# A third chunk of 334 columns, longer groups of tiled products, and another order of the work

## What was changed

The third chunk is computed in 334 columns (1101 - 768 = 333, made even). Tiled products are issued in groups of four (mixing), of four and five (attention) and of four, four and three (experts), where they were issued in pairs, with a last one alone where the count is odd. The mixing ring has 6 slots of 512 where it had 5. The same memory serves as 8 slots of 384 for attention, which used 4. The expert ring has 3 slots for silu and the product in place and 6 for the weighted product; it had 2, 2 and 4. The memory for this comes from `region` (3840 to 3264 columns), so that some loads of the set-up and `qk` use other places, and some waits go with them. The order of the steps and the offsets between the sides are new.

```diff
+WIDTH = [CW, CW, (T - 2 * CW + 1) // 2 * 2]
...
-        region = sb("region", [P, 3840])
+        region = sb("region", [P, 3264])
...
-        ring = sb("ring", [P, 5, HALF])
+        ring = sb("ring", [P, 6, HALF])
+        ring_a = ring[:, :, :].rearrange("p a b -> p (a b)").rearrange("p (a b) -> p a b", b=CW)
...
-        ring_y = sb("ring_y", [P, 8, CW])
-        hid = ring_y[:, 4:8, :]
+        ring_y = sb("ring_y", [P, 9, CW])
+        hid = ring_y[:, 3:9, :]
...
             off = max(0, (jt - 3 * c) * P)
-            return off, min(off, CW - 256)
+            return off, min(off, WIDTH[c] - 256)
...
-                    if s == 1:
+                    if s == 3:
                         banks.fill(XO, y_cols, upto(y_cols, c + 1))
-                    if s % 2:
+                    if s % 4 == 3:
 
                         pe.wait_ge(gated, upto(gated, m + 1))
-                        for i in (s - 1, s):
+                        for i in range(s - 3, s + 1):
...
-                    if jt % 2 or jt == NT - 1:
+                    if jt in (3, NT - 1):
 
                         pe.wait_ge(at_exp, upto(at_exp, n - 1))
-                        for i in ((jt - 1, jt) if jt % 2 else (jt,)):
+                        for i in range(0 if jt == 3 else 4, jt + 1):
                             h, key = i % 2, KEYS[i]
-                            pe.matmul(PS[C * h:C * h + C, XO, 0:CW], xv[0:key, i, :],
-                                      ring[0:key, (NT * c + i) % 4, 0:CW], start=(i == h), stop=(i >= NT - 2))\
+                            pe.matmul(PS[C * h:C * h + C, XO, 0:WIDTH[c]], xv[0:key, i, :],
+                                      ring_a[0:key, (NT * c + i) % 8, 0:WIDTH[c]], start=(i == h), stop=(i >= NT - 2))\
                                 .then_inc(av_part, 1)
...
-                        m = pe.matmul(PS[:, k, o:CW], kT[:, g, tile(jt)], qT[:, p, c * CW + o:(c + 1) * CW],
+                        m = pe.matmul(PS[:, k, o:WIDTH[c]], kT[:, g, tile(jt)], qT[:, p, c * CW + o:c * CW + WIDTH[c]],
                                       start=True, stop=True)
...
-                    both(pe, PS[0:GW[g], k, 0:CW], (w1_s[:, 0, gs], w1_s[:, 1, gs]), fc).then_inc(e_sum, 1)
+                    both(pe, PS[0:GW[g], k, 0:wide], (w1_s[:, 0, gs], w1_s[:, 1, gs]), fc).then_inc(e_sum, 1)
...
-                    if g % 2 or g == NG - 1:
+                    if g % 4 == 3 or g == NG - 1:
 
                         pe.wait_ge(e_hid, upto(e_hid, v + 1))
-                        for i in ((g - 1, g) if g % 2 else (g,)):
+                        for i in range(g // 4 * 4, g + 1):
                             h = i % 2
-                            pe.matmul(PS[C * h:C * h + C, YO, 0:CW], w2_s[0:GW[i], i, :],
-                                      hid[0:GW[i], (NG * c + i) % 4, :], start=(i == h), stop=(i >= NG - 2))\
+                            pe.matmul(PS[C * h:C * h + C, YO, 0:WIDTH[c]], w2_s[0:GW[i], i, :],
+                                      hid[0:GW[i], (NG * c + i) % 6, 0:WIDTH[c]], start=(i == h), stop=(i >= NG - 2))\
                                 .then_inc(e_part, 1)
...
-                    if n >= 4:
-
-                        act.wait_ge(av_part, upto(av_part, n - 3))
-                        act.wait_ge(at_added, upto(at_added, added(n - 4)))
+                    if n >= 8:
+
+                        act.wait_ge(av_part, upto(av_part, n - 7))
+                        act.wait_ge(at_added, upto(at_added, added(n - 8)))
...
-                    if u >= 2:
-                        act.wait_ge(e_mul, upto(e_mul, u - 1))
-                    act.activation(ring_y[0:GW[g], u % 2, :], PS[0:GW[g], k, 0:CW], ACT.Silu).then_inc(e_silu, 1)
+                    if u >= 3:
+                        act.wait_ge(e_hid, upto(e_hid, u - 2))
+                    act.activation(ring_y[0:GW[g], u % 3, 0:wide], PS[0:GW[g], k, 0:wide], ACT.Silu).then_inc(e_silu, 1)
...
-                    if u >= 2:
-
-                        dve.wait_ge(e_hid, upto(e_hid, u - 1))
-                    dve.tensor_tensor(ring_y[0:gw, 2 + u % 2, :], PS[0:gw, k, 0:CW], ring_y[0:gw, u % 2, :], ALU.mult)\
+                    dve.tensor_tensor(ring_y[0:gw, u % 3, 0:wide], PS[0:gw, k, 0:wide], ring_y[0:gw, u % 3, 0:wide], ALU.mult)\
                         .then_inc(e_mul, 1)
...
         TURNS_OF_A_BATCH = (
-            "u4 w1 u2 w2 u2 x1 u2 w2 u1 v1 u1 v2 w1 u1 v1 x1 w1 v1 w1 u3 v1 u5 v1 u1 w1 v1 w1 x1 u1 w1 v1 x1 "
...
+            "u1 v1 w1 u1 w1 u2 x1 u1 x1 u1 w1 u1 w1 x1 u1 w2 u11 v1 u1 w1 u1 v1 u1 w1 u1 x1 u2 x1 w1 x1 u1 x2 "
...
-        BEHIND = {"x": 0, "u": 43, "y": 77, "v": 82, "w": 68}
+        BEHIND = {"x": 0, "u": 41, "y": 77, "v": 75, "w": 63}
```

More of the change, by code:

```diff
@@ L137, in early_fusion_kernel @@
         hn_u = second.take(P, 6, C)
-        qk = second.take(P, 6, 96)
         rotated = Region(region, 2112)
@@ L144, in early_fusion_kernel @@
         hi_lo_u = sb("hi_lo_u", [P, 6, 2, C])
+        qk = hi_lo_u[:, :, :, :].rearrange("p t a c -> p (t a c)")[:, 0:6 * 96].rearrange("p (t n) -> p t n", t=6)
         hT = sb("hT", [P, 6 * P], FR)
@@ L416, in early_fusion_kernel @@
         p_down = sem("p_down")
+        p_slots = sem("p_slots")
         p_ch = sem("p_ch")
@@ L425, in early_fusion_kernel @@
         wstage = [ring_flat[:, NG * P * i:NG * P * (i + 1)].rearrange("p (g h c) -> p g h c", g=NG, h=2) for i in range(2)]
-        w2stage = region[0:C, 2112:2112 + FH]
-        attn_f = region[0:C, 2112 + T_IMG:2112 + T_IMG + P]
-        tok_f = region[0:C, 2112 + T_IMG + P:2112 + T_IMG + P + 384]
+        w2stage = gates_flat[0:C, 0:FH]
+        attn_f = wp[0:C, :, :].rearrange("p t n -> p (t n)")[:, 0:P]
+        tok_f = xv[0:C, :, :].rearrange("p t c -> p (t c)")[:, 0:384]
         flat_Y = Y[:, :, :].rearrange("p t c -> p (t c)")
@@ L484, in first_loads @@
                     sp.dma_start(dst[0:GW[-1], NG - 1, h, :], rows[(NG - 1) * P:FH, :]).then_inc(loaded, 16)
-            sp.wait_ge(p_gt, 2 * NTI)
+            sp.wait_ge(p_gt, 12)
             sp.dma_start(w2stage.rearrange("c (e k) -> c e k", e=NE), w2.rearrange("e c k -> c e k")).then_inc(p_w2_in, 16)
@@ L612, in setup_tensor @@
             pe.wait_ge(p_down, 2)
+            pe.wait_ge(p_slots, 1)
             yield "ready"
@@ L669, in setup_vector @@
             yield "down"
+            dve.wait_ge(p_slots, 1)
             yield "ready"
@@ L673, in setup_pool @@
             for name in S_NAMES:
[L674 to L678, removed]
+                if name == "ready":
+                    pool.wait_ge(p_down_T, 2)
+                    pool.memset(qp[:, :, :, :, 48:64], 0.0).then_inc(p_slots, 1)
                 yield name
@@ L742, in mix_tensor @@
                         pe.wait_ge(v_out, upto(v_out, 4))
-                    if s == 1:
+                    if s == 3:
                         banks.fill(XO, y_cols, upto(y_cols, c + 1))
-                    if s % 2:
+                    if s % 4 == 3:
                         pe.wait_ge(gated, upto(gated, m + 1))
-                        for i in (s - 1, s):
+                        for i in range(s - 3, s + 1):
                             h = i % 2
-                            pe.matmul(PS[C * h:C * h + C, XO, :], vt[:, i, :], ring[:, (NTI * c + i) % 5, :],
+                            pe.matmul(PS[C * h:C * h + C, XO, :], vt[:, i, :], ring[:, (NTI * c + i) % 6, :],
                                       start=(i == h), stop=(i >= NTI - 2)).then_inc(mixed, 1)
@@ L817, in mix_tensor @@
                     banks.fill(k, at_exp, upto(at_exp, n + 1))
-                    both(pe, PS[:, k, 0:CW], (ka[:, tile(jt)], xb[:, tile(jt)]),
-                         (qa[:, cols(c)], qb[:, cols(c)])).then_inc(at_sum, 1)
+                    own = slice(c * CW, c * CW + WIDTH[c])
+                    both(pe, PS[:, k, 0:WIDTH[c]], (ka[:, tile(jt)], xb[:, tile(jt)]),
+                         (qa[:, own], qb[:, own])).then_inc(at_sum, 1)
                 if n >= 2:
                     c, jt = (n - 2) // NT, (n - 2) % NT
-                    if jt == 1:
+                    if jt == 3:
                         banks.fill(XO, av_copy, upto(av_copy, c + 1))
-                    if jt % 2 or jt == NT - 1:
+                    if jt in (3, NT - 1):
                         pe.wait_ge(at_exp, upto(at_exp, n - 1))
-                        for i in ((jt - 1, jt) if jt % 2 else (jt,)):
+                        for i in range(0 if jt == 3 else 4, jt + 1):
                             h, key = i % 2, KEYS[i]
-                            pe.matmul(PS[C * h:C * h + C, XO, 0:CW], xv[0:key, i, :],
-                                      ring[0:key, (NT * c + i) % 4, 0:CW], start=(i == h), stop=(i >= NT - 2))\
+                            pe.matmul(PS[C * h:C * h + C, XO, 0:WIDTH[c]], xv[0:key, i, :],
+                                      ring_a[0:key, (NT * c + i) % 8, 0:WIDTH[c]], start=(i == h), stop=(i >= NT - 2))\
```

(75 more changed lines are left out.)

## The program it belongs to

```python
# mixing, 1024 tokens
scores   = einsum('btd,bsd->bts', x @ Wq + bq, x @ Wk + bk)
retained = einsum('bts,bsd->btd', d_gamma * scores, x @ Wv + bv)
y = retained @ Wo + bo;  h = where(y >= 0, y, prelu_a * y)
h = concatenate([h, txt], axis=1)                       # 1101 tokens
# attention over layernorm(h), one head of 64
h = h + softmax(q @ k.T * d**-0.5) @ xn
# block over layernorm(h): 4 query heads, 2 key heads of 16
x = x + (softmax(causal(q @ k.T / sqrt(16))) @ v) @ wo.T
weights = top-2 of softmax(rmsnorm(x) @ router_w.T), 8 experts of 170
out = sum_e weights[e] * ((silu(f @ w1[e].T) * (f @ w3[e].T)) @ w2[e].T)
```

## Where the time went without the edit

| | before |
|---|---|
| median of 3 runs | 1502.39 us |
| the profiled execution, its own time | 1504.19 us |
| its span in the trace | 1502.5 us |
| TensorE busy | 1410.3 us (94%) |
| VectorE busy | 1045.4 us (70%) |
| ScalarE busy | 864.1 us (58%) |
| GpSimd busy | 814.2 us (54%) |
| mean granted TensorE clock | 0.984 |

### One profiled run, no edit

One profiled execution on the slowest core, in us unless ns is written; L12 is line 12 of the kernel. 1 busy time (PEld: TensorE's weight loads), 2 busy tenths in 40 slices (PEclk: granted clock), 3 DMA queues, 4 the chain that ended last, 5 costly groups with the idle time before them and its releaser, 6 DMA issues.

```text
span 1502.5 us, 24147 instructions
## 1 busy us (share of the span) xinstructions
PE 1410.3 (94%) x8419; PEld 965.7 (64%) x8419; DVE 1045.4 (70%) x2138; ACT 864.1 (58%) x1720; POOL 814.2 (54%) x817
## 2 busy tenths in 40 slices
PE   5686999999999999999999999999999999998888
PEld 4355666676757666676667767676666767566555
DVE  2535865886759866787758868588668877588254
ACT  3333365755657465664657555674656646673665
POOL 2543536765286634865377642956357642773145
PEclk9898999999999999999999999999999999999999
DMA  6000000000000000000000000000000000000000
GB/s 176 10 1 8 1 1 1 8 1 8 1 1 9 1 9 1 8 2 1 9 1 8 1 9 1 2 8 1 8 2 9 0 9 1 1 1 1 8 1 9
DMA packets 28489, 12.73 MB, mean 8 GB/s; under 512 B 26272, under 2 KB 27312, under 8 KB 28368
## 3 DMA queue, kind: packets, MB, share of 16 engines
q1 hardware_dynamic: 27216, 6.99, 2.2%
q10 hardware_dynamic: 1152, 4.19, 0.8%
HBM read 8.92 MB, written 2.25 MB: 7 GB/s over the span
## 4 chain that ended last, share of the span: by engine, by line
PE 75%; POOL 10%; DVE 8%; ACT 3%; issue 3%; SPq 1%; DMA 0%; POOLq 0%; ACTq 0%; DVEq 0%
PE PS L689 16%; PE PS L690 13%; PE PS L1390 6%; PE PS L1478 6%; PE PS L1336 6%; PE PS L684 6%; PE PS L1374 6%; PE PS L829 4%; PE PS L750 4%; POOL ring_y L1897 3%; POOL region L1286 3%; PE PS L1467 2%; DVE nmp_y L1633 2%; POOL st_u L1258 1%; PE PS L1492 1%
## 5 line engine op out<-in xcount | busy, mean ns | idle before, releaser
L1897 POOL TENSOR_TENSOR ring_y<-ring_y 128x384 f32<-128x384 f32 x264 | 279.2, 1071 | 176.8 <-DVE ring_y L1843 173.4
L1528 ACT ACTIVATE ring_y<-PS 128x768 f32<-128x768 f32 (+3 forms) x288 | 191.4, 705 | 97.1 <-PE PS L1374 95.3
L1271 POOL TENSOR_TENSOR ring<-ring,gT 128x512 f32<-128x512 f32 x128 | 163.7, 1296 | 92.3 <-ACT ring L904 92.2
L1633 DVE TENSOR_REDUCE nmp_y<-PS 128x2 f32<-128x736 f32 (+4 forms) x176 | 168.1, 993 | 41.8 <-PE PS L1336 41.3
L689 PE MATMUL PS<-fT,w_s 128*128 128x384 f32 (+1 forms) x528 | 190.5, 361 | 1.5 <-DVE nmp_y L1633 1.0
L1593 ACT ACTIVATE ring_y<-PS 128x384 f32<-128x384 f32 (+1 forms) x264 | 129.2, 489 | 100.7 <-PE PS L690 99.7
L1286 POOL TENSOR_TENSOR region<-region,ring 128x384 f32<-128x384 f32 (+1 forms) x168 | 173.9, 1035 | 23.6
L1843 DVE TENSOR_TENSOR ring_y<-PS,ring_y 128x384 f32<-128x384 f32 (+1 forms) x264 | 145.7, 552 | 48.7 <-PE PS L1467 21.1
L690 PE MATMUL PS<-fT,w_s 128*128 128x384 f32 (+1 forms) x528 | 178.7, 338 | 0.0
L1336 PE MATMUL PS<-kT,qT 128*128 128x368 f32 (+5 forms) x480 | 144.7, 386 | 8.2 <-DVE qb L1049 2.1
L1867 POOL TENSOR_SCALAR_AFFINE_SELECT ring_y<-ring_y 128x512 f32<-128x512 f32 (+1 forms) x72 | 52.9, 735 | 175.1 <-ACT ring_y L1528 175.1
(11 more groups left out here) (250 smaller groups left out, 3006.4 us busy)
## 6 DMA issues: line engine op xcount, KB each, us to landing
qp<-in_L_tok_d_gamma_batched ACTq DMA_DIRECT2D x4, 512.0 KB, 4.4
region<-in_x SPq DMA_DIRECT2D x8, 256.0 KB
out<-hn_y SPq DMA_DIRECT2D x8, 256.0 KB
ring_y<-in_L_ffn_w SPq DMA_DIRECT2D x4, 320.0 KB, 4.3
pair_y<-in_L_tok_d_gamma_batched ACTq DMA_DIRECT2D x2, 512.0 KB, 5.0
region<-in_L_tok_d_gamma_batched ACTq DMA_DIRECT2D x2, 512.0 KB, 7.3
region<-in_L_ffn_w SPq DMA_DIRECT2D x1, 340.0 KB, 4.0
H<-in_txt SPq DMA_DIRECT2D x8, 19.2 KB
```

What stands on the lines that cost most here:

```text
L1271: pool.tensor_tensor(ring[:, n % 5, :], ring[:, n % 5, :], gT[:, n % NTI, half(n // NTI)], ALU.mult)\
L1528: act.activation(heads_of(u // 2)[0:key, :, p, keep:CW], PS[0:key, k:k + 2, keep:CW], ACT.Exp, scale=HD ** -0.5).then_inc(bx_exp, 1)
L1633: dve.tensor_reduce(dst, PS[:, k:k + 2, 0:(wide if t else P)], AX.X, ALU.max, negate=True)\
L1897: pool.tensor_tensor(hid[:, u % 4, :], ring_y[:, 2 + u % 2, :], hid[:, u % 4, :], ALU.mult)\
```

## Measured

Change in run time: -3.7%.

The kernel after takes 1447.73 us, the median of 4 runs (1447.62 to 1447.96), against 1504.19 us for the kernel before (4 runs in the same session). The ratio is 0.9625, with a 95% interval of 0.9607 to 0.9642: 3.6 to 3.9% faster, about 56 us.

What follows compares the result with a forecast made beforehand. TensorE was taken to bound the kernel where the change acts. 1502 us less 32 (narrow chunk) less 46 (longer groups) plus 12 (new waits) gave 1436 us, 8 in 10 between 1408 and 1468.

Steps and rivals of the forecast that it cites:

- The narrow chunk: Third chunk, 50 columns narrower: 2.2 us a batch in single-tile products, 1.8 us in tiled ones; 32 us over eight batches.
- 20 tiled steps at its 0.1 us: Tiled products in a third chunk: some 20 steps, each about 0.1 us shorter for 50 columns, giving 1.8 us.
- The long groups: Mixing, attention, experts: 176 fewer groups at 0.19 to 0.33 us save 33 to 58 us, middle 46 us.
- inside the groups: Tiled groups: up to 0.14 us of filling is also shared when pairs follow each other.
- New waits: TensorE nearer to the other engines waits more, and a group waits for its last tile: 12 us added.
- Order and offsets taken as nothing: Changed set-up and the offsets of the five sides: taken as nothing; the sum has no term for the order.
- The way to the other side: Rings emptied in bursts, ScalarE and GpSimd refill late: 152 groups wait 0.6 us more, 91 us; about 1515 us; slower 0.05.

## Looking back

### Why the prediction was right in the time and wrong in how it comes about

**The main cause.** The kernel became 56 us faster because TensorE, which is busy for 94% of the span, has less to do in two ways, and the second pays only in the new order. The narrow third chunk, with the longer rings but with pairs and the old order kept, gave 1475.13 us, 28 us less than the 1503.49 us of before. Long groups and new order together gave the other 27 us (1475.13 to 1447.73 us). Neither of these two gains alone: long groups in the old order made 1515.44 us of the 1475.13 us, and the new order with pairs made 1520.79 us.

**The narrow chunk, forecast at 32 us: right, if a little high.** It was worth 25.1 us with long groups in the old order and 29.7 us with long groups in the new one. With pairs, where the rings of the kernel before are lengthened in the same step, it was 28.4 us in the old order and 25.9 us in the new one. All four lie close together, which leaves little for the rings by themselves; they were not tried alone. Products of 384 columns start 0.17 to 0.18 us apart and those of 334 columns 0.15 us, so 50 columns are worth 0.02 us or a little more. The forecast worked with 0.0215 us; the distances that it names, 0.18 and 0.12 us for 384 and 256 columns, give 0.0234 us, and with 20 tiled steps at its 0.1 us its own figures come to 35 us.

**The long groups, forecast at 33 to 58 us: right in mechanism, the upper end in size.** Between the kernel with the narrow chunk, pairs and the old order and the kernel after, the distances between the starts of products show 33.3 us less in entering and leaving tiled groups (281 visits where there were 449, about 0.2 us each) and 26.2 us less inside the groups. The second was given as a possibility. It is real: four tiles in one group take 1.44 us, two pairs 1.60 us. That a change of tiling drains TensorE is stated by the Trainium skill, TensorEngine Tiling (Array Packing), Tiling Modes; the trace agrees as far as it shows a cost of about 0.2 us for entry and exit together. In time the groups are worth 73 us in the new order (1520.79 to 1447.73 us), and cost 40 us in the old one.

**New waits, forecast at 12 us because TensorE comes nearer to the other engines: wrong in size and in reason.** By the same distances they are 41 us (152.1 to 192.9 us; 35 us where products are told apart by line), and they do not come from a faster TensorE. With the narrow chunk, pairs and the old order TensorE waits 153.5 us, as long as before. With the new order put into the kernel before, where TensorE has no less to do, it waits 198.0 us. All four kernels in the new order wait 189 to 198 us. A part of the waits does not show as idle time: in the kernel after idle time is 18.8 us more than before, and the rest lies in longer distances between products that still count as busy.

**Order and offsets taken as nothing: the step that failed.** The forecast took the changed set-up and the offsets between the sides as nothing and gave the new string of steps no term. Order and offsets together are worth 68 us with the long groups (1515.44 to 1447.73 us) and cost 43 to 46 us with pairs. In the old order the long groups take work from TensorE and add 74 us of waits (153.5 to 227.2 us). One place shows how. A group of four puts TensorE's work behind a wait for the last of its tiles. With pairs TensorE works off the first two tiles while GpSimd makes the other two, and waits 1.11 and 0.75 us. With a group of four it is out of work for 2.46 us, and then runs the group at half clock: 2.76 us for what takes 1.44 us at 2.4 GHz. That wait stands six times in the trace. In all, TensorE waits 26.6 us for GpSimd ahead of the expert groups in that kernel, 15.0 us with pairs in the same order and 13.0 us in the kernel after. So waits of this kind are a small part of the 74 us; the rest is spread over many places, and its cause stays open. The clock takes a share too: with long groups in the old order the mean granted clock is 0.971, with pairs 0.984. In full-clock time 44 us are missing against 24 us, so up to 20 of the 40 us between the two kernels. Which moves of the new order make it fit the groups was not tried, nor the string and the offsets apart.

**The way to the other side, forecast at about 1515 us by longer waits of the groups, is what happens without the new order:** 1515.44 us. That the two numbers agree is luck: the forecast put 91 us of waits against 78 us of saved work, and the distances show 75 us against 60 us. The reason named, late tiles behind the groups, fits the place above; that refilling in bursts makes them late was not shown. In the forecast it got a small chance, although nothing in it had looked at whether the new order cures it.

So 1436 us were forecast and 1447.73 us measured, close because two errors partly cancelled, which is luck: the time that TensorE loses was put at 78 us and is about 97 us (1331.6 to 1234.6 us without the waits), and the waits at 12 us where they are 41 us.

### What to carry to other kernels

A fixed order of work is fitted to the grouping of its products. Moving work behind a later wait can turn a saving on the limiting engine into a loss (1475.13 to 1515.44 us), and a new order alone can cost as much, so the two are tried together and each gain is judged as a pair. Cutting columns that carry no data needs no new order: it gave 25 to 30 us whichever order and grouping stood around it, in two of the four cases with longer rings. Before adding up a saving on a busy engine, look at which engine feeds the regrouped product, and how many of its operations stand in a row just ahead.

### What the runs showed of the hardware that was not expected

Short waits in a stream that is otherwise busy came with half clock (1.2 GHz) on TensorE. With the old order and long groups, a wait of 2.46 us stands in a stretch of 6 us with a granted clock of 0.72. With pairs in the new order, a wait of 1.59 us and a row of small products are followed by 0.57 over 8 us, and products of 384 columns start 0.32 us apart rather than 0.18 us. It is not so each time: in that trace a wait of 1.59 to 1.63 us stands seven times, and in the 10 us that follow the granted clock is 0.66 five times and 1.00 twice (from 994 and from 1169 us on). Over the whole span these two kernels have a mean granted clock of 0.971, the kernel after 0.982. In full-clock time that is 44 us missing (0.029 of 1518 us) against 26 us (0.018 of 1446 us): up to 18 us of what they lose. The Trainium skill, TensorE: Matmul & The Clock Gate, What's actually happening, says that the clock is gated by how busy TensorE has been recently; the traces agree in that these falls stand in or shortly behind waits. In the kernel after, the longest wait for GpSimd between 200 and 1250 us is 1.1 us, and the granted clock there is 1.00.

A tiled group of two tiles and a single tile take the same time: ahead of the change a last tile alone (80 rows) took 0.79 us and a pair 0.80 us. The row of the single tile and the one behind it, in the kernel before:

```profile
811.25 0.86 PE L1478 MATMUL PS<-ring_y,w_s 80*64 80x384 f32 x2
812.04 0.44 PE L689 MATMUL PS<-fT,w_s 128*128 128x384 f32 x1
```
